# Graph layers on one core: ScalarE's edge loop over half a graph, the root between the rectifiers, VectorE's inversion behind row 14

**Profile.** One profiled execution on the slowest core, in us unless ns is written; L12 is line 12 of the kernel. 1 busy time (PEld: TensorE's weight loads), 2 busy tenths in 40 slices (PEclk: granted clock), 3 DMA queues, 4 the chain that ended last, 5 costly groups with the idle time before them and its releaser, 6 DMA issues.

```text
span 3025.4 us, 98521 instructions
## 1 busy us (share of the span) xinstructions
PE 2629.1 (87%) x19792; PEld 2452.4 (81%) x20130; DVE 2573.6 (85%) x10517; ACT 2786.7 (92%) x18627; POOL 2734.8 (90%) x7515
## 2 busy tenths in 40 slices
PE   5888699888888888889888888888898888888897
PEld 4766488888888888888888888888888888888887
DVE  4877399888888888889888888888898888888898
ACT  3888599999999999999999999999999999999998
POOL 2556599999999999999999999999999999999998
PEclk9999799999999999999999999999999999999999
DMA  3343200000000000000000000000000000000000
GB/s 96 112 125 95 62 6 8 8 8 7 8 9 9 8 9 6 8 9 8 9 8 6 9 8 8 9 6 8 9 8 9 8 6 9 8 8 8 6 8 7
DMA packets 117454, 58.04 MB, mean 19 GB/s; under 512 B 32064, under 2 KB 115520, under 8 KB 117056
## 3 DMA queue, kind: packets, MB, share of 16 engines
q1 hardware_dynamic: 117056, 54.69, 6.6%
HBM read 35.78 MB, written 18.87 MB: 18 GB/s over the span
## 4 chain that ended last, share of the span: by engine, by line
ACT 50%; POOL 29%; issue 10%; PE 7%; DVE 2%; DMA 1%; SPq 0%; POOLq 0%; ACTq 0%; DVEq 0%
ACT junk L717 38%; POOL hid L842 28%; ACT hida L708 6%; PE psum L559 4%; ACT sd L725 2%; ACT y L588 2%; PE psum L400 1%; ACT att L625 1%; DVE acc L1099 1%; PE psum L552 1%; DMA c_kept<-c 0%; PE psum L487 0%; POOL fin L848 0%; PE psum L520 0%; PE psum L433 0%
## 5 line engine op out<-in xcount | busy, mean ns | idle before, releaser
L842 POOL TENSOR_SCALAR hid<-ab 128x128 f32<-128x128 f32 x7168 | 2500.2, 368 | 79.8 <-PE psum L559 77.8
L717 ACT ACTIVATE junk<-psum 128x128 f32<-128x128 f32 x8192 | 2396.8, 615 | 68.5 <-PE psum L559 62.2
L717 ACT ACTIVATION_READ_ACCUMULATOR junk<-psum 128x1 f32 x8192 | 2328.8, 548 | 0.0
L1099 DVE SCALAR_TENSOR_TENSOR acc<-psum,wt,acc 128x128 f32<-128x128 f32 x8064 | 2159.1, 335 | 0.0
L559 PE MATMUL psum<-w2c,hid 128*128 128x128 f32 x14336 | 1960.9, 278 | 215.4 <-DVE acc L1099 162.8
L559 PEld LDWEIGHTS psum<-w2c,hid 128*128 128x128 f32 x14336 | 1963.4, 195 | 66.4
L552 PE MATMUL psum<-cb,ones 128*128 128x512 bf16 x1727 | 667.5, 386 | 82.1 <-DVE acc L1099 59.9
L708 ACT ACTIVATE hida<-ab 128x128 f32<-128x128 f32 x1024 | 525.8, 737 | 0.0
L552 PEld LDWEIGHTS psum<-cb,ones 128*128 128x128 bf16 x2048 | 200.8, 98 | 353.9 <-DVE acc L1099 334.2
L1071 DVE RECIPROCAL rs<-sd 128x16 f32<-128x16 f32 x512 | 129.7, 253 | 320.1 <-ACT sd L725 317.0
L725 ACT ACTIVATE sd<-ss,eps_c 128x16 f32<-128x16 f32 x512 | 311.5, 608 | 43.0 <-issue 43.0
(11 more groups left out here) (124 smaller groups left out, 1217.5 us busy)
## 6 DMA issues: line engine op xcount, KB each, us to landing
cb<-c_kept SPq DMA_DIRECT2D x512, 10.5 KB
c_kept<-c SPq DMA_DIRECT2D x48, 128.0 KB, 3.1
xq<-in_x_dram SPq DMA_DIRECT2D x16, 256.0 KB, 2.8
adjq<-in_adj_dram SPq DMA_DIRECT2D x16, 256.0 KB, 2.9
x_all<-in_x_dram SPq DMA_DIRECT2D x16, 256.0 KB, 3.4
adj_all<-in_adj_dram SPq DMA_DIRECT2D x16, 256.0 KB, 3.8
adjr<-in_adj_dram SPq DMA_DIRECT2D x16, 256.0 KB, 2.8
a_kept<-ats SPq DMA_DIRECT2D x16, 256.0 KB, 2.4
```

Of the source, the lines that this page charges most:

```text
L717: last = nc.scalar.activation(junk[:, slot * J + m, :], z_of(c, m), ACT.Square, accum_out=ss[:, slot, m:m + 1])
L842: last = nc.gpsimd.tensor_scalar(hid[:, h % HR, m, :], ab[:, buf, 0, :], BIG, ab[:, buf, 1, j:j + 1], ALU.min, ALU.max)
L1099: nc.vector.scalar_tensor_tensor(out=a, in0=z_of(c, m), scalar=wt[:, slot, m:m + 1], in1=before, op0=ALU.mult, op1=ALU.add).then_inc(s_acc, 1)
```

**Starting point.**

- median of 3 runs: 3030.03 us (3026.58 to 3032.16)
- profiled execution: 3027.22 us, span 3025.4 us
- busy share: ACT 92%, POOL 90%, PE 87%, DVE 85%
- granted TensorE clock, mean: 0.975
- instructions: 98521
- chain that ended last: ACT 50%, POOL 29%, issue 10%, PE 7%, DVE 2%

**Reference program.**

```python
hi = einsum('bsh,hk->bsk', x, W1[:H])
hj = einsum('bsh,hk->bsk', x, W1[H:])
h = relu(hi[:, :, None, :] + hj[:, None, :, :] + b1)     # 64 x 128 x 128 x 128
y = einsum('bijk,kl->bijl', h, W2) + b2
y = layernorm(y, gamma, beta)                            # over l
x = layernorm(x + einsum('bij,bijh->bih', adj, y))
```

**Patch.** ScalarE's loop body goes from two graphs (16 chunks) to half a graph (4 chunks), in a loop of two inside the loop over graphs. The buffer of `ab` and the column of the bias, constants before, are computed from the loop's number. The order within a chunk changes: 16 squares, one rectifier tile, the root of this chunk, the second rectifier tile; before, 2 squares, the root of the chunk before, 6 squares, both rectifiers, 8 squares. The root of a graph's finish is taken behind its last chunk and not in its sixth. VectorE inverts behind row 14 (12 before) and weighs behind row 15 (14 before); its later finish steps move accordingly.

```diff
-    INVERT_AT = 12
-    WEIGH_AT = 14
+    INVERT_AT = 14
+    WEIGH_AT = 15
...
-            def relus(b, c, buf, loaded=None):
-                if loaded is not None:
-                    act.wait_ge(s_ab2[buf], loaded)
-                for m in range(AJ):
-                    j = c * J + PJ + m
-                    last = nc.scalar.activation(hida[:, c % AR, m, :], ab[:, buf, 0, :], ACT.Relu,
-                                                bias=ab[:, buf, 1, j:j + 1])
-                last.then_inc(s_hida, 1)
+            def loaded(n):
+                act.wait_ge(s_ab2[0], (n // 2) * 32 + 32)
+                free(act, s_ab2[1], ((n + 1) // 2) * 32)
+
+            def relus(half, i, tiles):
+                buf = (half // 2) % 2
+                at = buf * (2 * P) + (half % 2) * (HALF * J)
+                a_of = ab[:, :, :, :].rearrange("p b t n -> p (b t n)")
+                for m in tiles:
+                    last = nc.scalar.activation(hida[:, i % AR, m, :], a_of[:, bass.ds(buf * (2 * P), P)], ACT.Relu,
+                                                bias=a_of[:, bass.ds(at + (P + i * J + PJ + m), 1)])
+                if m == AJ - 1:
+                    last.then_inc(s_hida, 1)
...
-            def edge_graph(b, buf, next_loaded, first=False, last=False):
-                for c in range(CHUNKS):
-                    g = b * CHUNKS + c
-                    if not (first and c == 0):
-                        squares(g, c, range(EARLY))
-                        deviation(g - 1, c - 1)
-                        squares(g, c, range(EARLY, RELU_AT))
-                    if c + AHEAD < CHUNKS:
-                        relus(b, c + AHEAD, buf)
-                    elif not last:
-                        relus(b + 1, c + AHEAD - CHUNKS, 1 - buf, next_loaded if c + AHEAD == CHUNKS else None)
-                    if not (first and c == 0):
-                        squares(g, c, range(RELU_AT, J))
-                    if c == 5 and not first:
-                        finish_deviation(b - 1)
+            def half_graph(half, first=False, last=False):
+                for i in range(HALF):
+                    g = half * HALF + i
+                    if not (first and i == 0):
+                        squares(g, i, range(J))
+                    at = (half, i + AHEAD) if i + AHEAD < HALF else (half + 1, i + AHEAD - HALF)
+                    wanted = not (last and i + AHEAD >= HALF)
+                    if wanted and i + AHEAD == HALF:
+                        loaded((half + 1) // 2)
+                    if wanted:
+                        relus(*at, range(1))
+                    deviation(g, i)
+                    if wanted:
+                        relus(*at, range(1, AJ))
...
-            with act.Fori(1, GRAPHS // 2 - 1) as p:
-                edge_graph(p * 2, 0, p * 32 + 32)
-                edge_graph(p * 2 + 1, 1, p * 32 + 64)
+            with act.Fori(1, GRAPHS - 1) as b:
+                with act.Fori(0, 2) as h:
+                    half_graph(b * 2 + h)
+                finish_deviation(b - 1)
...
-            FINISH = {0: 0, 3: 1, 4: 2, 6: 3, 7: 4}
+            FINISH = {(0, 0): 0, (3, 3): 1, (4, 3): 2, (7, 4): 3, (7, 8): 4}
```

More of the change, by code:

```diff
@@ L54, in graph_layers_kernel @@
     AR = 4
-    RELU_AT = 8
+    HALF = 4
     BIG = 3.0e38
@@ L730, in finish_deviation @@
                 nc.scalar.activation(fsd[:, 0:1], fmv[:, 1:2], ACT.Sqrt, bias=eps_c[:, 0:1]).then_inc(s_fsd, 1)
-            EARLY = 2
             AHEAD = 2
-            def edge_graph(b, buf, next_loaded, first=False, last=False):
-                for c in range(CHUNKS):
-                    g = b * CHUNKS + c
-                    if not (first and c == 0):
-                        squares(g, c, range(EARLY))
-                        deviation(g - 1, c - 1)
-                        squares(g, c, range(EARLY, RELU_AT))
-                    if c + AHEAD < CHUNKS:
-                        relus(b, c + AHEAD, buf)
-                    elif not last:
-                        relus(b + 1, c + AHEAD - CHUNKS, 1 - buf, next_loaded if c + AHEAD == CHUNKS else None)
-                    if not (first and c == 0):
-                        squares(g, c, range(RELU_AT, J))
-                    if c == 5 and not first:
-                        finish_deviation(b - 1)
+            def half_graph(half, first=False, last=False):
[12 more added lines that the diff above has]
+                        relus(*at, range(1, AJ))
             normalise(2, y2, LAST, s_x3)
-            for c in range(AHEAD):
-                relus(0, c, 0, 32 if c == 0 else None)
+            loaded(0)
+            for i in range(AHEAD):
+                relus(0, i, range(AJ))
             squares(0, 0, range(J // 2))
@@ L758, in _ @@
             l3_bias(LAST)
-            edge_graph(0, 0, 32, first=True)
-            edge_graph(1, 1, 64)
-            with act.Fori(1, GRAPHS // 2 - 1) as p:
-                edge_graph(p * 2, 0, p * 32 + 32)
-                edge_graph(p * 2 + 1, 1, p * 32 + 64)
-            edge_graph(GRAPHS - 2, 0, (GRAPHS // 2) * 32)
-            edge_graph(GRAPHS - 1, 1, None, last=True)
-            deviation(GRAPHS * CHUNKS - 1, CHUNKS - 1)
+            half_graph(0, first=True)
+            half_graph(1)
+            with act.Fori(1, GRAPHS - 1) as b:
+                with act.Fori(0, 2) as h:
+                    half_graph(b * 2 + h)
+                finish_deviation(b - 1)
+            half_graph(2 * GRAPHS - 2)
+            half_graph(2 * GRAPHS - 1, last=True)
+            finish_deviation(GRAPHS - 2)
             finish_deviation(GRAPHS - 1)
@@ L1063, in _ @@
             s_frd = sem("finish_inverted")
-            FINISH = {0: 0, 3: 1, 4: 2, 6: 3, 7: 4}
-            FINISH_AFTER = 3
+            FINISH = {(0, 0): 0, (3, 3): 1, (4, 3): 2, (7, 4): 3, (7, 8): 4}
             def invert(g, c):
@@ L1092, in edge_graph @@
                                 dve.wait_ge(s_fin, 3 * b - 2)
-                            if c in FINISH and FINISH[c] == 2 and m == FINISH_AFTER and not first:
+                            if FINISH.get((c, m)) == 2 and not first:
                                 dve.wait_ge(s_fin, 3 * b - 1)
@@ L1100, in edge_graph @@
                                                            in1=before, op0=ALU.mult, op1=ALU.add).then_inc(s_acc, 1)
-                        if c in FINISH and m == (0 if FINISH[c] == 0 else FINISH_AFTER) and not first:
-                            finish(b - 1, FINISH[c])
+                        if (c, m) in FINISH and not first:
+                            finish(b - 1, FINISH[c, m])
                         if m == INVERT_AT and not (last and c == CHUNKS - 1):
```

**Estimate beforehand.** GpSimd's hidden rows were taken to bound the kernel, ScalarE nearly level; removing ScalarE's turn stands could save at most about 115 us. Half was taken: 3030 - 55 = 2975 us, range 2930 to 3060 us.

**Outcome.** New time over old: 0.9653, so faster.

The changed kernel takes 2924.05 us, the median of four runs (2921.8 to 2926.47), against 3029.24 us for the kernel before in the same runs: a ratio of 0.9653 with a 95% interval of 0.9636 to 0.9669.

The account below looks back on a forecast made before the run.

Parts of the forecast that it names:

- the fetching of a body too long to be kept: At the turn of ScalarE's 16-chunk loop: stands of 1.00 and 1.42 us come from instruction fetching; four chunks should be kept.
- The forecast of 55 us: Whole kernel: the predicted saving, about half of the possible 115 us, taking 3030 us to 2975 us.
- the two bounds: Edge stage, two graphs without stands: GpSimd 16 x 4.95 = 79.2 us, ScalarE 16 x 4.91 = 78.6 us, against 83.
- at most 115 us: ScalarE's loop turns: largest saving over 31 turns if two graphs fall from 83 us to the bounds.
- computed addresses, more turns and a root that waits: Work added on ScalarE: rectifier addresses, four turns for one, root behind one rectifier; perhaps 0.1 us a chunk.
- a cap by GpSimd's idle time: GpSimd's waits for TensorE: its 79.8 us of idle time was to cap the saving lower than 115 us.
- That halving: Last step of the forecast: about half of the possible 115 us is taken, 3030 - 55 = 2975 us.
- The rival named in the forecast: ScalarE's loop: every turn costs 2.42 us whatever the body's length, 88.3 us per two graphs, about 3195 us; slower given 0.23.

**Why the kernel became faster, and why the forecast was too small.**

**The cause.** ScalarE's loop of two graphs stood still at its turn, and a body of half a graph doesn't. With the half-graph loop alone, the order within a chunk and VectorE's rows as before, the kernel took 2927.44 us against 3024.63, 97 us less, where the whole change brought 105. With all of the change but a body of one graph it took 3030.55 us, as slow as before. In the kernel before ScalarE is idle for 108.8 us between 480 and 2910 us, after the change for 0.2.

**What the stand is.** The forecast read it as the fetching of a body too long to be kept. The DMA view bears that out. In the kernel before, one packet of the instruction queue falls between 1519 and 1520.2 us, ahead of the first stand; none falls in that stand (1520.2 to 1521.3 us); two fall between 1521.3 and 1522 us, where the second begins. In the kernel with a body of one graph two fall between 1526.1 and 1528.1 us, within its stand. The line of the queue in these last two views:

```profile
q14 instruction: 2, 0.02, 7.3%
...
q14 instruction: 2, 0.02, 3.0%
```

The packets of the whole run go from 387 (3.17 MB) to 176 (1.44 MB) with the short body and to 482 (3.95 MB) with the body of one graph. The Trainium skill, "Runtime: NRT & Kernel Launch", section "Instruction fetch mechanics", says that a taken branch to a target outside the two blocks at hand has to wait for that block by DMA; the trace agrees, with 1.1 to 2.3 us a stand. It puts the two blocks at 512 instructions for most engines, and a body of one graph with about 350 instructions in the trace, which might be thought to fit, still stood about 1.9 us at every turn. Here the measurement decides: a body isn't safe because it is under that figure. Where between four and eight chunks the edge lies wasn't measured, nor whether it is the length alone: each edit also moved the body in memory.

**Why the time fell by all of it.** The forecast of 55 us had the cause right and the size wrong. It had the two bounds nearly right: it gave GpSimd 4.95 us a chunk and ScalarE 4.91, and after the change GpSimd takes 4.98 (39.80 us a graph). From those bounds it worked out at most 115 us, and then took half of it, for computed addresses, more turns and a root that waits, put at perhaps 0.1 us a chunk (51 us over 512 chunks), and for a cap by GpSimd's idle time. That halving is the step that failed: 105 us came. ScalarE's roots after the change stand at 1964.01, 1968.87 and 1973.76 us, and its plain chunks take 4.82 to 4.90 us, no more than the 4.91 before; the squares run at 0.25 us each, with no stand at the short turns. Two sorts of chunk are longer. The one with a graph's finishing root and the turn of the outer loop takes 5.29 us, where the chunk with that root took 4.99 before; so of the added work the trace shows about 0.3 us a graph, where 0.1 us a chunk would be 0.8. The other, of 5.2 us, has short pauses of the squares, 0.25 and 0.1 us, which the table of waits does not count. Over a graph ScalarE goes at GpSimd's 39.8 us. The other brake, GpSimd's 79.8 us of idle time, was no cap either: its waits went to zero and its tiles became 18.7 us cheaper in sum as well (2500.2 to 2481.5 us); why they became cheaper wasn't looked into. The 115 us itself was counted with 31 turns; the loop makes 30 passes, and the trace shows 29 turns with a stand.

**Why the stands cost more than their own length here.** The 29 turns stood for some 80 us, and the kernel lost 105. Before, the root of a chunk came two squares into the next one, so behind both stands: VectorE waited 3.05 us, TensorE 3.22 us and GpSimd at last 1.14 us. After some turns TensorE's granted clock fell too. These windows of the kernel before (us, then the busy time of PE, PEld, DVE, ACT and POOL, then the granted clock) follow a turn at 2020 us, after which TensorE had been idle for 3.26 us:

```profile
2023.00:2025.00 2.00, 0.00 (x0) 0.19 (x2) 1.29 (x7) 1.63 (x13) 2.00 (x7) 1.00 0.01 4
2025.00:2027.00 2.00, 1.96 (x9) 1.85 (x10) 2.00 (x10) 1.99 (x13) 0.50 (x2) 0.55 0.00 0
2027.00:2029.00 2.00, 2.00 (x11) 1.93 (x10) 1.37 (x6) 1.11 (x9) 1.98 (x6) 0.60 0.03 5
2029.00:2031.00 2.00, 2.00 (x19) 1.96 (x18) 1.26 (x6) 2.00 (x16) 0.97 (x4) 1.00 0.00 0
```

At 0.55 to 0.60 (so mostly at 1.2 GHz, not 2.4) a group of eight matmuls, at 2027.03 us, took 1.81 us; at 1.00, at 2028.89 us, one took 1.05. From turn to turn it was 81.83 us in a stretch with a clock of 1.00, and 83.81 us in one with 0.96, though that turn's stands were 0.3 us longer too; the clock's share isn't separated from theirs. After the change the clock is 1.00 in each window of 500 us between 500 and 2500 us, and 0.97 to 0.99 before. With the root ahead of the turn and one stand a turn the kernel loses less than the stands' length: with all of the change but a body of two graphs ScalarE was idle for 57.4 us and the kernel took about 40 us more than with the short body, and with a body of one graph 118.1 and 106.

**The rest of the change.** In the kernel with the short body it brings little: with VectorE's rows alone put back the time is 2920.49 us, with ScalarE's order put back too 2927.44 us on the same chip. With a long body it matters. VectorE's later rows alone took the kernel before to 0.9911 of its time (0.9871 to 0.9950), and all of the change but a body of two graphs to 2960.31 us, 64 us under the kernel before, with one stand of about 1.9 us a turn and the root ahead of it. ScalarE's new order alone brought nothing (1.0013, 0.9993 to 1.0033), but its turn stood for 3.4 us, in two stands. So how many stands a turn has, and where, changed with edits that have nothing to do with the loop. Whether the position of the body in memory decides it wasn't tried. The worth of the root's place by itself stays open too.

**The rival named in the forecast**, that every turn costs the stand whatever the length of the body, is out: of the 124 passes of half a graph none ends in one. It would have made the kernel about 3195 us, and it took 2924.05.

**What to carry to other kernels.**

A stand put down to "issue" (or to an engine that was long done) at the turn of a loop, with packets of the instruction queue in it or just ahead of it, is most likely a body that has to be fetched again: shorten that engine's body until the stand is gone, and check in the trace that it is, since half the length may only double the number of stands. When an engine's stand is removed, work out the bound that is left from a stretch where nobody waits and forecast that, unless a row shows that the added work costs time. In a loop that must stay long, what other engines wait for can be tried ahead of the turn; by itself that brought nothing here (1.0013), because the turn then stood for longer.

**What the runs showed of the hardware.**

A loop body of eight chunks on ScalarE stood about as long at its turn (1.9 to 2.3 us) as one of sixteen (1.8 to 2.1), and one of four not at all; the one of eight turns twice as often, so the time is no steady function of the body's length: 2924, 3031 and 2960 us for 4, 8 and 16 chunks. A turn can have a second stand of 1.3 to 1.7 us a few instructions on, even between a square and the read of its accumulator. Another engine can have a longer body without harm: GpSimd's of two graphs, about 300 instructions in the trace, turned with 0.0 us of idle time before its tiles in the changed kernel. Computed addresses on ScalarE's rectifiers, 1024 of them, left 0.2 us of idle time on it.
